# Forming the low half of a split state on GpSimd in a four-layer graph network kernel

## The chip, the cores and the metric

The kernel runs on one core of one Trainium2 chip. A core has a matrix engine (TensorE, PE), a vector engine (VectorE, DVE), an activation engine (ScalarE, ACT), a general engine (GpSimd, POOL) and a queue engine that starts transfers (SyncE, SP). The metric is the time of one execution on the device in microseconds (us); the time of a kernel is the median of its runs.

## The reference

The input `x` is 128 graphs of 64 nodes with 256 features, `adj` a 64x64 weighted adjacency matrix shared by all. Four graph layers follow one another, each with a residual and a layer norm:

```python
x = layernorm(x + L0(x, adj, adj, ...))      # gated graph network, 3 steps
x = layernorm(x + L1(x, adj, Wq, Wk, Wv))    # products of nodes, scaled by adj
x = layernorm(x + L2(x, ..., adj))           # masked attention with 8 heads
x = layernorm(x + L3(x, W, a, beta, adj))    # graph attention with elu
```

The change lies in L0, which is this loop:

```python
h = x
for _ in range(3):
    a = adj @ h                                # a_in and a_out alike
    av = concat([a, a])
    z = sigmoid(lin(av, w3) + lin(h, u3))
    r = sigmoid(lin(av, w4) + lin(h, u3))
    hv = tanh(lin(av, w5) + lin(r * h, u5))
    h = (1 - z) * h + z * hv
```

## The kernel before, in words

The 128 graphs are worked on in 16 groups of 512 tokens (8 graphs). Features lie on the partitions in two halves, f=0 and f=1, so a state such as `h` is two tiles of 128x512 floats.

Matrix products are made in three passes for precision. An operand is split into a high part, rounded to the type fp32r, and a low part, the remainder: `hh` and `hl` of the state `h`, `ah` and `al` of the neighbours' sum `a`. The helper `parts3` multiplies weight high by state high, weight low by state high, and weight high by state low, for both halves: six matmuls, of which the third needs `hl` of f=0 and the sixth `hl` of f=1.

There are three streams in flight at a time: A is L0 of one group, B is L1 and the front of L2 of the group before it, C is the rest of L2 and L3 of the group before that. A table `ORDER`, written by hand, lists the chunks (stream, chunk, step) of one turn of the loop. Every engine walks the same table and does its own share of each chunk in that order; semaphores join the engines. Nothing is reordered when the program runs. These chunks of the table make a step of L0:

- `turn_x` (only ahead of the first step): PE transposes the input into PSUM, ACT copies it to `h` and rounds it to `hh`, DVE forms `hl`; GpSimd copies the input to `x_res` for the residual. In `ORDER` GpSimd's chunk `elu` of stream C (two additions) stands ahead of it.
- `neighbours`: PE multiplies by the adjacency matrix, ACT makes `ah`, DVE makes `al`.
- `gate_u`: PE multiplies `u3` by `hh` and `hl`. It waits for `al`, `hh` and `hl`.
- `gate_r`, `gate_z`, `gate_w`, `gate_v`: the gates; PE's matmuls, ACT's tanh, DVE's products.
- `update`: DVE makes the new state in three instructions for each half (lines 1044, 1047, 1050); ACT rounds each half to `hh` as soon as it is there (line 806); then DVE forms `hl` of the next step (line 1019), after the last step not at all.
- `turn_h`: PE transposes the new state (line 577), ACT copies it to `h_tok` (line 849), which `neighbours` of the next step multiplies (line 521).

Between `update` and the `gate_u` that needs its `hl` there are chunks of the other streams. Lines of other streams that are spoken of: 1178 and 1032 on VectorE, 374, 392, 401 and 407 on GpSimd. GpSimd's share of the loop is small: it copies `x_res`, makes the powers and products of 4 numbers per row for the layer norms, and five additions.

Of the kernel before, what the change touches and what calls it, by code (L numbers as in the profile page):

```python
# [20 lines left out]
F32 = mybir.dt.float32  # L21
F32R = mybir.dt.float32r
ALU = mybir.AluOpType
# [4 lines left out]
STEPS = 3  # L28
# [38 lines left out]
def gnn_kernel(nc, x, adj, w3, w3_b, u3, u3_b, w4, w4_b, w5, w5_b, u5, u5_b, Wq, Wk, Wv,  # L67
# [5 lines left out]
    H = D // P  # L73
# [8 lines left out]
    with ExitStack() as ctx:  # L82
        def sb(name, shape, dt=F32):
            return ctx.enter_context(nc.sbuf_tensor(name, shape, dt))

        def sig(name, per=0):
            return Signal(ctx.enter_context(nc.semaphore(name)), per)
# [33 lines left out]
        h = sb("h", [P, H, GT])  # L121
        hh, hl = sb("hh", [P, H, GT], F32R), sb("hl", [P, H, GT], F32R)
# [75 lines left out]
        hh_ready, hl_ready = sig("hh_ready", STEPS * H), sig("hl_ready", STEPS * H)  # L198
# [56 lines left out]
        def run(chunks, i):  # L255

            for stream, name, n, late in ORDER:
                g = i + {"P": 3, "A": 3, "B": 2, "C": 1}[stream] - late
                if stream == "P" and not first(g):
                    continue  # L260
                if name in chunks and not (isinstance(g, int) and not 0 <= g < GROUPS):
                    chunks[name](g, n)

        def whole_program(eng, chunks):
            for i in range(-3, 1):
                run(chunks, i)
            with eng.Fori(1, GROUPS - 3) as g:
                run(chunks, g)
            for i in range(GROUPS - 3, GROUPS):
                run(chunks, i)  # L270

        def first(g):
            return isinstance(g, int) and g == 0
# [45 lines left out]
        def _(pool):  # L319
# [39 lines left out]
            def turn_x(g, step):  # L359
                if not first(g):  # L360
                    pool.wait_ge(pre1_ready.s, pre1_ready.at(g - 1, 2))
                pool.wait_ge(x_loaded.s, x_loaded.at(g, 16))
                pool.sem_inc(passed_pool.s, 1)
                nc.gpsimd.tensor_copy(x_res[:, :, :], x_in[:, :, :]).then_inc(x_copied.s, 1)

            def norm(g, n, s):
                pool.wait_ge(ln_vareps[s].s, ln_vareps[s].at(g, 2 * n + 2))
                if n == 2 or (n == 0 and not first(g)):
                    pool.wait_ge(ln_out[s].s, ln_out[s].at(g, max(n - 1, 0) * T))
                nc.gpsimd.tensor_tensor(ln_rs[s][:, :], ln_ve[s][:, :], minus_half[:, :], ALU.pow  # L370
                                        ).then_inc(ln_rstd[s].s, 1)
                if (s, n) != (2, 0):
                    pool.wait_ge(ln_rstd[s].s, ln_rstd[s].at(g, n + 1))
                    nc.gpsimd.tensor_tensor(ln_nb[s][:, :], ln_nm[s][:, :], ln_rs[s][:, :], ALU.mult  # L374
                                            ).then_inc(ln_shift[s].s, 1)
# [28 lines left out]
            def elu(g, n):  # L404
                for k in range(2):
                    pool.wait_ge(elu_ready.s, elu_ready.at(g, k + 1))
                    nc.gpsimd.tensor_tensor(pre[:, 2 * k:2 * k + 2, :], pre[:, 2 * k:2 * k + 2, :],  # L407
                                            y3[:, 2 * k:2 * k + 2, :], ALU.add).then_inc(pre4_ready.s, 1)

            whole_program(pool, dict(turn_x=turn_x, stats_x=stats_x, stats_y=stats_y, stats=stats, mix1=mix1, product_q=product_q,  # L410
                                     project=project, elu=elu))

        @block.tensor
# [548 lines left out]
        def _(dve):  # L962
            f32 = lambda ap: ap.bitcast(F32)
            TT = nc.vector.tensor_tensor
# [48 lines left out]
                dve.sem_inc(p_done_dve.s, 1)  # L1013
                dve.wait_ge(p_done_act.s, 1)

            def split_h(g, step):
                for f in range(H):
                    dve.wait_ge(hh_ready.s, hh_ready.at(g, step * H + f + 1))
                    TT(hl[:, f, :], h[:, f, :], f32(hh[:, f, :]), ALU.subtract).then_inc(hl_ready.s, 1)  # L1019

            def turn_x(g, step):
                split_h(g, 0)

            def neighbours(g, step):
                for f in range(H):
                    dve.wait_ge(ah_ready.s, ah_ready.at(g, step * H + f + 1))
                    TT(al[:, f, :], psA[:, f, :], f32(ah[:, f, :]), ALU.subtract).then_inc(al_ready.s, 1)  # L1027
# [12 lines left out]
            def update(g, step):  # L1040
                k = step * H
                for f in range(H):
                    dve.wait_ge(th_ready.s, th_ready.at(g, k + f + 1))
                    TT(th[:, f, :], th[:, f, :], h[:, f, :], ALU.subtract).then_inc(d_ready.s, 1)  # L1044
                    dve.wait_ge(tz_ready.s, tz_ready.at(g, k + f + 1))
                    dve.wait_ge(d_ready.s, d_ready.at(g, k + f + 1))
                    nc.vector.scalar_tensor_tensor(out=th[:, f, :], in0=tz[:, f, :], scalar=1.0, in1=th[:, f, :],  # L1047
                                                   op0=ALU.add, op1=ALU.mult).then_inc(zd_ready.s, 1)
                    dve.wait_ge(zd_ready.s, zd_ready.at(g, k + f + 1))
                    nc.vector.scalar_tensor_tensor(out=h[:, f, :], in0=th[:, f, :], scalar=0.5, in1=h[:, f, :],  # L1050
                                                   op0=ALU.mult, op1=ALU.add).then_inc(hn_ready.s, 1)
                if step < STEPS - 1:
                    split_h(g, step + 1)

            def turn_h(g, step):
                if step < STEPS - 1:
# [140 lines left out]
            def elu(g, n):  # L1197
# [6 lines left out]

            whole_program(dve, dict(
                prep_gates=prep_gates, prep_b_low=prep_b_low, prep_c=prep_c, prep_done=prep_done,
                turn_x=turn_x, neighbours=neighbours, gate_r=gate_r, gate_z=gate_z, update=update, turn_h=turn_h,
                stats_x=stats_x, stats_y=stats_y, stats=stats, turn_y=turn_y, turn_c=turn_c, products_t=products_t, relate=relate, mix1=mix1, residual1=residual1,
                softmax=softmax, divide=divide, project=project, residual2=residual2, logits3=logits3,
                softmax3=softmax3, elu=elu))  # L1210
# [29 lines left out]
```

## Time and profile before

| | before |
|---|---|
| median of 3 runs | 1647.67 us (1646.66 to 1651.08) |
| profiled execution, its own time | 1650.75 us |
| profiled execution, span | 1648.9 us |
| granted TensorE clock, mean | 0.971 of full speed |
| PE busy | 1532.7 us, 93% |
| VectorE busy | 1081.0 us, 66% |
| ScalarE busy | 871.8 us, 53% |
| GpSimd busy | 278.3 us, 17% |
| VectorE at line 1019 (`hl`) | 96 instructions, 74.5 us |

The span is from the first to the last instruction of one profiled execution. Busy is the time in which an engine had an instruction under way; an engine that waits for a semaphore isn't busy. A turn of the loop takes some 96 us, and the span is 16 groups passing through it, with a start and an end in which only some of the streams run. In a row of the timeline, what stands in brackets is the idle time of the engine ahead of the row, and the instruction that ended it.

### The profile page before, as it was taken

The page shows a single profiled execution, that of the slowest core. Times are in us where ns is not written, and L with a number is a line of the kernel's source. Part 1 is how long each engine was busy: PE and PEld are TensorE (multiplying, and loading weights), DVE is VectorE, ACT ScalarE, POOL GpSimd, SP SyncE. Part 2 cuts the span into 40 slices and gives each one's busy share as a digit, 9 for nine tenths or more (in the row PEclk, how much of TensorE's full clock was granted, in tenths as well). Part 3 has the DMA queues.
Part 4 walks back from the last instruction along what each step waited for, and adds up shares of the span by engine and source line. Part 5 has one row for each costly group of instructions (what it writes and reads, how often), then busy time and mean ns, then how long its engine had stood idle before and what let it go on. Part 6 is the DMA issues. An engine that isn't in the chain of part 4 may idle for free.

```text
span 1648.9 us, 28744 instructions
## 1 busy us (share of the span) xinstructions
PE 1532.7 (93%) x11149; PEld 1249.8 (76%) x11149; DVE 1081.0 (66%) x2438; ACT 871.8 (53%) x1568; POOL 278.3 (17%) x293
## 2 busy tenths in 40 slices
PE   7899999999999999999999999999999999999753
PEld 6687777878777787877878787787878778787652
DVE  4454758678585766858576685857668585776643
ACT  4444555555555555555555555555555555555432
POOL 4000111202021120202112021211202121120311
PEclk9899999999999999999999999999999999999785
DMA  4000000000000000000000000000000000000000
GB/s 139 1 14 1 14 2 1 26 1 26 0 25 0 0 25 0 25 0 25 0 0 25 0 25 0 25 0 0 25 0 25 0 25 0 0 13 1 14 14 13
DMA packets 20888, 22.00 MB, mean 13 GB/s; under 512 B 1552, under 2 KB 19728, under 8 KB 20848
## 3 DMA queue, kind: packets, MB, share of 16 engines
q1 hardware_dynamic: 20224, 21.04, 3.9%
q8 instruction: 28, 0.46, 0.1%
q0 software_dynamic: 624, 0.40, 0.1%
q14 instruction: 12, 0.10, 0.0%
HBM read 13.05 MB, written 8.39 MB: 13 GB/s over the span
## 4 chain that ended last, share of the span: by engine, by line
PE 72%; DVE 17%; ACT 7%; issue 3%; POOL 1%; DMA 0%; DVEq 0%; ACTq 0%; SPq 0%; POOLq 0%
PE psA L481 32%; PE psB L481 6%; PE psB L496 5%; PE psA L568 5%; PE psA L521 4%; PE psC L496 3%; DVE th L1047 3%; DVE h L1050 3%; DVE th L1044 3%; PE psB L629 3%; ACT vbd L910 2%; PE psB L587 2%; PE psC L742 2%; PE psB L640 2%; PE psC L481 2%
## 5 line engine op out<-in xcount | busy, mean ns | idle before, releaser
L1044 DVE TENSOR_TENSOR th<-th,h 128x512 f32<-128x512 f32 x96 | 66.0, 688 | 207.7 <-ACT th L836 207.7
L568 PE MATMUL psA<-tr,u5t 128*128 128x512 f32 x384 | 172.5, 592 | 0.0
L407 POOL TENSOR_TENSOR pre<-pre,y 128x512 f32<-128x512 f32 x32 | 41.8, 1324 | 683.5 <-DVE pre L1203 683.5
L836 ACT ACTIVATE th<-psA,bias_h 128x512 f32<-128x512 f32 x96 | 66.0, 688 | 148.2 <-PE psA L568 147.9
L568 PEld LDWEIGHTS psA<-tr,u5t 128*128 128x128 f32 x384 | 71.6, 189 | 71.7 <-issue 69.0
L816 ACT COPY tz<-psA 128x512 f32<-128x512 f32 x96 | 56.1, 584 | 95.0 <-PE psA L481 95.0
L1032 DVE SCALAR_TENSOR_TENSOR tr<-tr,h 128x512 f32<-128x512 f32 x96 | 65.1, 689 | 51.4 <-ACT tr L824 50.9
L521 PE MATMUL psA<-adjT_bd,h_tok 128*128 128x128 f32 x512 | 73.5, 304 | 26.4 <-ACT h_tok L849 26.4
L806 ACT CAST hh<-h 128x512 fp32r<-128x512 f32 x96 | 58.1, 624 | 75.2 <-DVE h L1050 75.2
L824 ACT ACTIVATE tr<-psA,bias_r 128x512 f32<-128x512 f32 x96 | 65.9, 687 | 52.0 <-PE psA L481 51.9
L481 PE MATMUL psA<-hh,u3h 128*128 128x512 f32 x192 | 81.4, 424 | 12.9 <-DVE al L1027 12.0
L830 ACT ACTIVATE tz<-tz,bias_z 128x512 f32<-128x512 f32 x96 | 69.0, 719 | 44.1 <-DVE tz L1038 42.8
L854 ACT ACTIVATE y<-pre,ln_nbC,ln_rsC 128x256 f32<-128x256 f32 x128 | 66.6, 593 | 44.2 <-POOL ln_nbC L374 44.2
L521 PEld LDWEIGHTS psA<-adjT_bd,h_tok 128*128 128x128 f32 x512 | 67.6, 213 | 29.0 <-ACT h_tok L849 27.8
L370 POOL TENSOR_TENSOR ln_rsC<-ln_veC,minus_half 128x4 f32<-128x4 f32 x48 | 48.7, 1015 | 233.6 <-DVE ln_nmC L1080 233.6
L1038 DVE TENSOR_TENSOR tz<-psA,tz 128x512 f32<-128x512 f32 x96 | 66.1, 688 | 30.4 <-PE psA L481 30.3
L1019 DVE TENSOR_TENSOR hl<-h,hh 128x512 fp32r<-128x512 f32 x96 | 74.5, 790 | 16.6 <-ACT hh L806 14.0
L1027 DVE TENSOR_TENSOR al<-psA,ah 128x512 fp32r<-128x512 f32 x96 | 63.4, 684 | 31.6 <-ACT ah L811 31.4
L1095 DVE TENSOR_TENSOR yTl<-psB,yTh 128x512 fp32r<-128x512 f32 x64 | 41.3, 686 | 61.9 <-ACT yTh L873 61.9
L811 ACT CAST ah<-psA 128x512 fp32r<-128x512 f32 x96 | 56.5, 588 | 44.7 <-PE psA L521 41.9
L481 PE MATMUL psA<-ah,w5h 128*128 128x512 f32 x192 | 78.0, 406 | 0.0
L481 PE MATMUL psA<-ah,w3h 128*128 128x512 f32 x192 | 77.6, 404 | 0.1
(239 smaller groups left out, 4578.3 us busy)
## 6 DMA issues: line engine op xcount, KB each, us to landing
x_in<-in_x_dram SPq DMA_DIRECT2D x16, 512.0 KB, 4.1
out_dram<-y SPq DMA_DIRECT2D x16, 512.0 KB, 3.0
probs<-in_L_gnn_w_w_dram SPq DMA_DIRECT2D x2, 512.0 KB, 6.4
y<-in_L_gnn_w_qkv_dram SPq DMA_DIRECT2D x2, 384.0 KB, 9.4
probsT<-in_L_gnn_u_w_dram SPq DMA_DIRECT2D x2, 256.0 KB, 6.4
probsT<-in_L_gnn_w_w_dram SPq DMA_DIRECT2D x1, 512.0 KB, 7.8
pre<-in_L_gnn_Wv_dram SPq DMA_DIRECT2D x1, 256.0 KB, 8.6
pre<-in_L_gnn_Wq_dram SPq DMA_DIRECT2D x1, 256.0 KB, 9.6
```

The lines of the kernel that those rows point to most:

```text
L481: last = nc.tensor.matmul(out, w_[:, c, cols], x_[:, c, :], start=start and n == 0, stop=stop and n == 3 * H - 1, skip_group_check=reopened)
L496: last = nc.tensor.matmul(out, x_[:, c, rows], w_[:, c, cols], start=n == 0, stop=n == 3 * H - 1)
L521: last = nc.tensor.matmul(psA[:, f, t * P:(t + 1) * P], src[:, t, f * P:(f + 1) * P], adjT_bd[:, :], start=True, stop=True)
L568: last = nc.tensor.matmul(dst, u5t[:, c, cols], rh[:, c, :], start=False, stop=(c == H - 1))
L824: nc.scalar.activation(tr[:, f, :], psA[:, f, :], ACT.Tanh, bias=bias_r[:, f:f + 1], scale=0.5).then_inc(tr_ready.s, 1)
L830: nc.scalar.activation(tz[:, f, :], tz[:, f, :], ACT.Tanh, bias=bias_z[:, f:f + 1], scale=0.5).then_inc(tz_ready.s, 1)
L836: nc.scalar.activation(th[:, f, :], psA[:, f, :], ACT.Tanh, bias=bias_h[:, f:f + 1]).then_inc(th_ready.s, 1)
L854: nc.scalar.activation(dst[:, t, :], src[:, t, :], ACT.Identity, bias=ln_nb[s][:, t:t + 1], scale=ln_rs[s][:, t:t + 1]).then_inc(ln_out[s] ...
L1019: TT(hl[:, f, :], h[:, f, :], f32(hh[:, f, :]), ALU.subtract).then_inc(hl_ready.s, 1)
L1032: nc.vector.scalar_tensor_tensor(out=rh[:, f, :], in0=tr[:, f, :], scalar=1.0, in1=h[:, f, :], op0=ALU.add, op1=ALU.mult).then_inc(rh_read ...
L1038: TT(tz[:, f, :], psA[:, f, :], tz[:, f, :], ALU.add).then_inc(zsum_ready.s, 1)
L1044: TT(th[:, f, :], th[:, f, :], h[:, f, :], ALU.subtract).then_inc(d_ready.s, 1)
```

## The change

The instruction that forms `hl` is taken out of VectorE's `turn_x` and `update` and put into GpSimd's, at the same places of `ORDER`. It is the same subtraction of the same tiles, with the same waits for `hh_ready` and the same signal `hl_ready`. In GpSimd's `turn_x` it stands behind the copy to `x_res`. Nothing else is edited; VectorE's lines move by 3 (1044 becomes 1047, 1050 becomes 1053) or by 1 further on.

```diff
@@ gpsimd
                 nc.gpsimd.tensor_copy(x_res[:, :, :], x_in[:, :, :]).then_inc(x_copied.s, 1)
+                split_h(g, 0)
+
+            def split_h(g, step):
+                for f in range(H):
+                    pool.wait_ge(hh_ready.s, hh_ready.at(g, step * H + f + 1))
+                    nc.gpsimd.tensor_tensor(hl[:, f, :], h[:, f, :], hh[:, f, :].bitcast(F32), ALU.subtract
+                                            ).then_inc(hl_ready.s, 1)
+
+            def update(g, step):
+                if step < STEPS - 1:
+                    split_h(g, step + 1)
@@ vector
-            def split_h(g, step):
-                for f in range(H):
-                    dve.wait_ge(hh_ready.s, hh_ready.at(g, step * H + f + 1))
-                    TT(hl[:, f, :], h[:, f, :], f32(hh[:, f, :]), ALU.subtract).then_inc(hl_ready.s, 1)
-
-            def turn_x(g, step):
-                split_h(g, 0)
-
...
-                if step < STEPS - 1:
-                    split_h(g, step + 1)
```

VectorE in the loop, ahead of the second step of a group (`th` and `h` are `update`, `tTl` is stream B's next chunk); before:

```order
317 L1044 TENSOR_TENSOR th<-th,h 128x512
318 L1047 SCALAR_TENSOR_TENSOR th<-tz,th 128x512
319 L1050 SCALAR_TENSOR_TENSOR h<-th,h 128x512
320 L1018 REGISTER_ALU
321 L1019 TENSOR_TENSOR hl<-h,hh 128x512
322 L1018 REGISTER_ALU
323 L1019 TENSOR_TENSOR hl<-h,hh 128x512
324 L1105 TENSOR_TENSOR tTl<-psB,tTh 128x512 x2
```

and of the change:

```order
304 L1047 TENSOR_TENSOR th<-th,h 128x512
305 L1050 SCALAR_TENSOR_TENSOR th<-tz,th 128x512
306 L1053 SCALAR_TENSOR_TENSOR h<-th,h 128x512
307 L1106 TENSOR_TENSOR tTl<-psB,tTh 128x512 x2
308 L1163 ISA
```

The two `hl` instructions are gone from behind the last instruction of `update`, and `tTl` follows it directly.

GpSimd at the start of a turn of the loop (`pre` is stream C's `elu`, `x_res` the copy, `ln_rsA` the layer norm of stream A); before:

```order
60 L407 TENSOR_TENSOR pre<-pre,y 128x512
61 L406 REGISTER_ALU
62 L407 TENSOR_TENSOR pre<-pre,y 128x512
63 L361 ISA
64 L362 ISA
65 L364 COPY x_res<-x_in 128x1024
66 L369 REGISTER_ALU
67 L370 TENSOR_TENSOR ln_rsA<-ln_veA,minus_half 128x4
```

and of the change:

```order
75 L418 TENSOR_TENSOR pre<-pre,y 128x512
76 L361 ISA
77 L362 ISA
78 L364 COPY x_res<-x_in 128x1024
79 L369 ISA
80 L370 TENSOR_TENSOR hl<-h,hh 128x512
81 L369 REGISTER_ALU
82 L370 TENSOR_TENSOR hl<-h,hh 128x512
83 L380 REGISTER_ALU
84 L381 TENSOR_TENSOR ln_rsA<-ln_veA,minus_half 128x4
```

The pair of the first step stands behind the two additions and the copy. The pairs of the other two steps stand further on between small layer norm instructions, where GpSimd has nothing under way when `update` ends.

## Rows read from the trace of the kernel before

**Rows 1.** Busy time, share of the span and instructions of each engine.

```profile
PE 1532.7 (93%) x11149; PEld 1249.8 (76%) x11149; DVE 1081.0 (66%) x2438; ACT 871.8 (53%) x1568; POOL 278.3 (17%) x293
```

**Rows 2.** List of waits, PE: waited for, us in total, times, longest.

```profile
PE psA L481 <- DVE al L1027: 12.0, 15, 0.9
```

**Rows 3.** Instructions of line 401: count, ns min/median/max.

```profile
L401 POOL TENSOR_TENSOR y<-y x32: 1265/1300/1317, 190.6 to 1604.7; 128x512 f32<-128x512 f32 x32
```

**Rows 4.** Timeline, behind the update ahead of step three: start, us, engine, line.

```profile
628.95 0.62 ACT L806 CAST hh<-h 128x512 fp32r<-128x512 f32 x1 [1.50 <-DVE h L1050]
630.75 1.07 ACT L849 COPY h_tok<-psA 128x512 f32<-128x512 f32 x2
631.87 2.05 PE L521 MATMUL psA<-adjT_bd,h_tok 128*128 128x128 f32 x16 [1.76 <-ACT h_tok L849]
634.43 0.50 PE L481 MATMUL psA<-hh,u3h 128*128 128x512 f32 x1
```

**Rows 5.** Timeline, update ahead of the second step, three engines.

```profile
681.60 0.62 ACT L806 CAST hh<-h 128x512 fp32r<-128x512 f32 x1 [0.56 <-DVE h L1050]
682.27 0.69 DVE L1047 SCALAR_TENSOR_TENSOR th<-tz,th 128x512 f32<-128x512 f32 x1
683.00 0.69 DVE L1050 SCALAR_TENSOR_TENSOR h<-th,h 128x512 f32<-128x512 f32 x1
683.75 0.66 PE L577 MATMUL psA<-ident,h 128*128 128x128 f32 x4 [0.23 <-DVE h L1050]
```

**Rows 6.** Timeline of GpSimd beside VectorE at two places, and two line summaries.

```profile
L1178 DVE TENSOR_TENSOR e<-e,adj x16: 425/426/958, 226.2 to 1623.7; 128x256 f32<-128x256 f32 x16
1561.88 2.40 POOL L392 TENSOR_TENSOR y<-y,beta_bc 128x1024 f32<-128x1024 f32 x1 [4.00 <-PE psB L587]
1563.60 0.96 DVE L1178 TENSOR_TENSOR e<-e,adj 128x256 f32<-128x256 f32 x1
667.94 1.28 DVE L1032 SCALAR_TENSOR_TENSOR tr<-tr,h 128x512 f32<-128x512 f32 x2
668.09 0.59 POOL L374 TENSOR_TENSOR ln_nbC<-ln_nmC,ln_rsC 128x4 f32<-128x4 f32 x1
L374 POOL TENSOR_TENSOR ln_nbC<-ln_nmC,ln_rsC x32: 200/201/682, 209.7 to 1643.4; 128x4 f32<-128x4 f32 x32
```

**Rows 7.** Timeline, the first step of a group in the loop.

```profile
656.47 2.62 POOL L407 TENSOR_TENSOR pre<-pre,y 128x512 f32<-128x512 f32 x2 [44.53 <-DVE pre L1203]
659.04 1.03 POOL L364 COPY x_res<-x_in 128x1024 f32<-128x1024 f32 x1
659.18 2.04 DVE L1019 TENSOR_TENSOR hl<-h,hh 128x512 fp32r<-128x512 f32 x2
659.46 1.32 ACT L811 CAST ah<-psA 128x512 fp32r<-128x512 f32 x2
661.88 0.50 PE L481 MATMUL psA<-hh,u3h 128*128 128x512 f32 x1 [0.85 <-DVE al L1027]
663.14 0.39 PE L481 MATMUL psA<-hl,u3h 128*128 128x512 f32 x1
```

**Rows 8.** Timeline, start of the program, group 0.

```profile
16.99 0.40 PE L481 MATMUL psA<-hl,u3h 128*128 128x512 f32 x1
17.69 0.39 PE L481 MATMUL psA<-hl,u3h 128*128 128x512 f32 x1
17.14 1.04 POOL L364 COPY x_res<-x_in 128x1024 f32<-128x1024 f32 x1 [0.21 <-POOL vbd L353]
34.30 1.15 ACT L806 CAST hh<-h 128x512 fp32r<-128x512 f32 x2
```

**Rows 9.** Two loop turns (busy by engine, PEclk granted), and a timeline row.

```profile
276.00:372.00 96.00, 92.94 (x694) 75.99 (x694) 66.75 (x152) 53.77 (x97) 16.61 (x16) 1.00 0.04 12
372.00:469.00 97.00, 94.26 (x694) 77.39 (x694) 66.48 (x152) 53.42 (x97) 16.51 (x16) 0.98 0.04 11
438.30 3.21 PE L521 MATMUL psA<-adjT_bd,h_tok 128*128 128x128 f32 x16 [1.76 <-ACT h_tok L849]
```

## What the change should do to the time

> **What bounds the kernel now.** I read the page first, then the list of waits, then the timeline of one loop turn engine by engine. The page's busy line [rows 1] shows TensorE (PE) at 93% of the span and GpSimd (POOL) at 17%: only what makes PE stand still moves the time, and GpSimd seems to have room for 96 more instructions. The list of waits tells where PE stands still. Its wait for `al` is 12.0 us over 15 places [rows 2]; 13 of these are the same place, the first step of groups 3 to 15, at 0.85 to 0.86 us each. The timeline shows the other two places of a turn, both behind `update`: PE waits 1.76 us for `h_tok` before the third step and 0.23 us for `h` before the second [rows 4, 5]. In both, the last thing waited for is VectorE's (DVE) final instruction of `update`, L1050 of the second half (f=1): PE waits on it directly in [rows 5]; in [rows 4] ScalarE (ACT) must make `hh` of it first, then works through its queue to `h_tok`. Whatever delays that L1050 is paid in full; PE takes its instructions in order and all else of the turn is chained to PE.
>
> **What the change moves.** 96 subtractions leave DVE, and each of its later instructions may come that much earlier; of these only `al` of the first step is waited for by PE (below). On GpSimd a two-input operation on 128x512 floats takes 1.30 us in the median, 1.27 at least [rows 3]; no row shows one with the rounded output type. I take 1.30 and keep 1.27 as the lower bound, and as the upper 2.4, what GpSimd needs for twice the elements [rows 6]. The Trainium skill (Perfetto Trace Analysis, GPSIMD Engine Instruction) warns that a GpSimd span is unreliable and wants start-to-start spacing. The two adds of [rows 7] start at 656.47 and the copy behind them at 659.04, which by that rule is 1.285 each; the sum below would be about 0.5 us less.
>
> *Second and third step.* `hl` of f=0 may start when `hh` of f=0 is there: 681.60 + 0.62 = 682.22 [rows 5]. DVE was past its `update` when it formed `hl`. GpSimd isn't behind it: it starts while DVE still has L1047 and L1050 of f=1 to do (682.27 and 683.00). Both of these take two tensors from SBUF, and so does the subtraction. What then happens, [rows 6] show: GpSimd's two-input add ran from 1561.88 to 1564.28; DVE's L1178, also with two SBUF tensors, was issued at 1563.60 and took 0.96 instead of its median 0.426, ending 0.28 behind GpSimd. DVE stood until GpSimd's whole instruction was through; 0.28 is then what 256 elements need, so 512 need 0.55. [Rows 7] have it again: the first `hl`, issued under the GpSimd copy, ended after it, and the pair took 2.04 where `update`'s instructions of that size take 0.69 each. The other way round, GpSimd's small multiplication at 668.09 waited for DVE's L1032 and slipped in between that and the next, back-to-back L1032 [rows 6]: 0.59 for an instruction of 0.20 in the median. So GpSimd gets in even where DVE leaves no gap.
>
> Two orders are possible. GpSimd first: it holds 682.25 to 683.55, L1047 ends at 684.10, L1050 0.73 later at 684.83 instead of 683.69, 1.14 late. DVE first: L1047 is through at 682.96, GpSimd then streams 1.1 to 1.3 us, to 684.06 to 684.26, and L1050 ends 0.55 later, 684.61 to 684.81: 0.92 to 1.12 late. I take 1.0. The bounds are 0 (GpSimd gets in only after L1050) and 1.3 (a whole GpSimd instruction). PE's second half of `turn_h` [rows 5] and, in the other step, `hh`, `h_tok` and `neighbours` [rows 4] move by as much. `hl` itself isn't late: f=1 follows `hh` of f=1 and is there about 2 us after L1050, while `gate_u` starts 5.5 us after it (628.9 to 634.43, [rows 4]); and DVE's next instructions with two SBUF tensors come only when it is done. There are 32 such updates (16 groups, two each). In group 0's first, ACT makes both `hh` in one go from 34.30, which is after `update` [rows 8], so 31 count: **31 x 1.0 = +31 us** (0 to 40).
>
> *First step.* Now DVE does `hl` from 659.18 and is held up by the copy, so `al` comes late and PE starts `gate_u` at 661.88 [rows 7]. Afterwards DVE has nothing ahead of `al`: the first of the two `ah` is there at about 660.1, its `al` 0.7 later, and PE, free at 661.03 by the row and feeding a little earlier, starts near 660.85. But `gate_u` wants `hl` too, f=0 in its third and f=1 in its sixth matmul. GpSimd's adds and copy end at 660.07 [rows 7]; `hl` follows at 661.37 and 662.67. The sixth matmul stands 1.26 behind the first (661.88 to 663.14) and the third 0.70 before the sixth (16.99 to 17.69 in [rows 8]). So the third would stand at 661.41: just met. The sixth would stand at 662.11 and waits until 662.72. Before, it was at 663.14; so 0.42 is won, less 0.1 for the slower feed after a stop (from first to third 0.56, not two times 0.23): 0.3. In groups 0 to 2 there is no such wait to win. **13 x 0.3 = -3.9 us** (-11.1, the whole wait, to 0). Cover for the rest: DVE's `al` and statistics there take at most one SBUF tensor.
>
> *Start.* In group 0 GpSimd first sets up constants and parameter loads; its copy is at 17.14 to 18.18 [rows 8]. `hl` then comes at 19.5 and 20.8, but PE uses it at 16.99 and 17.69 [rows 8]: 20.85 - 17.69 = **+3.2 us** once (3 to 5); nothing else runs there that could take it up.
>
> *Clock.* One turn in three (4 of 12) has a granted clock of 0.98 instead of 1.00 [rows 9]. Behind the 1.76 us gap, `neighbours` then runs at the lower of the two levels (1.2 instead of 2.4 GHz): 3.21 instead of 2.05 us [rows 4, 9], 1.16 more. With that gap 1.0 us longer, and 0.23 grown to 1.2 in the other step, more turns should have it. Bounds: none of the 8 others, or two in every turn (20 x 1.16 = 23). I take half of the 8: **+5 us**.
>
> Sum: 31 - 3.9 + 3.2 + 5 = **+35.3 us**. The profiled execution took 1650.75 (span 1648.9), so it would take 1686; it lay 3.1 above the median of the runs, 1647.67. Against the median: **1683 us**. The likeliest case by itself, with 0.85 to 1.2 a step and 0 to 14 for the clock, is 1670 to 1702.
>
> **The rivals.**
> *No hold-out, no change:* GpSimd waits through DVE's pair and takes the port after L1050. Then -3.9 + 3.2, **1647 us**. `hl` would still be in time (two instructions of 1.3 from 628.92 end at 631.5, needed from 635.0). For it: the row of L1178 has GpSimd in first, whereas here the two ask within 0.1 us of one another. Against it: the multiplication at 668.09 got in between two DVE instructions. The Trainium skill (Advanced Engine Details and Errata, VectorE Performance Modes) names GpSimd and the two-port modes of VectorE as what blocks each other, and `update`'s instructions, at about an element a cycle, are not such; read so, it gives this rival. The trace disagrees with that reading, by the 0.96 us of L1178 [rows 6]. In the Trainium skill, SBUF — State Buffer (Who interferes with whom) adds instructions with two SBUF inputs, against which the second to issue waits for the whole of the first; by that, too, L1050 is late by about 1 us. 13 in 100.
> *Faster:* no hold-out, and `hl` met in the first step because GpSimd's adds run a little earlier: the whole 0.85 goes. -11.1 + 3.2, **1640 us**. It decides from the point where `hl` of f=1 lands by 662.1, 0.6 us earlier than my sum. The three GpSimd instructions ahead of it speak against. 5 in 100.
> *Dearer subtraction:* 2.4 us for the rounded output. About 2.1 a step (65), the sixth matmul of the first step at 664.9 (13 x 1.9 = 25), 5.4 at the start, 14 for the clock: **1757 us**. It decides from a subtraction of about 1.6 us on, where the first step loses instead of winning. No row speaks for it, and none against. 6 in 100.
>
> **How the numbers follow.** The forecast case has 76 in 100. Range: 1656 (hold-outs of 0.3 us, or partly taken up elsewhere) to 1708 (1.3 a step and 14 for the clock); it leaves out the three rivals. About 0.3%, 5 us, is what a measurement of this kernel can tell from no change. Faster by more: 5 in 100; within: 13; slower: 82.
>
> **What would show it.** DVE's L1047 or L1050 of f=1 (new line numbers 1050 and 1053) at 1.2 to 1.9 us instead of 0.69, in the second and third step alone; PE's wait before the second half of `turn_h` near 1.2 and before `neighbours` near 2.8 us; no wait for `al` in the first step, but one for `hl` inside `gate_u`; a wait of some 3 us for `hl` at 17 us; more turns with a granted clock under 1.00. I am wrong if these DVE instructions stay at 0.69, or GpSimd's `hl` isn't 1.3 us long where it runs alone.

## The result, and the profile after

| | before | after |
|---|---|---|
| median of the compared runs | 1647.16 us (1646.48 to 1651.08, 4 runs) | 1691.77 us (1690.03 to 1693.46, 4 runs) |
| profiled execution, its own time | 1650.75 us | 1693.46 us |
| its span | 1648.9 us | 1691.6 us |
| granted TensorE clock, mean | 0.971 | 0.960 |

After over before is 1.0266 [1.0246, 1.0285]: the changed kernel is slower, by 44.6 us between the medians. The forecast was 1683 us, 1656 to 1708.

The page of after, busy time of each engine (answers to [rows 1]):

```profile
PE 1553.5 (92%) x11149; PEld 1261.3 (75%) x11149; DVE 1045.4 (62%) x2342; ACT 871.8 (52%) x1568; POOL 415.7 (25%) x389
```

PE executes the same 11149 matmuls and is busy 20.8 us longer; the rest of the span's 42.7 us must be waiting. The list of waits of after, for PE: waited for, us in total, times, longest (answers to [rows 2]):

```profile
PE psA L588 <- DVE h L1053: 38.2, 37, 2.3
PE psA L532 <- ACT h_tok L860: 27.1, 17, 1.8
PE psA L492 <- POOL hl L370: 7.1, 15, 3.1
...
PE psA L492 <- DVE al L1030: 0.8, 2, 0.5
```

The same list of before has, beside the wait for `al` [rows 2]:

```profile
PE psA L521 <- ACT h_tok L849: 26.4, 17, 1.8
PE psA L577 <- DVE h L1050: 12.8, 23, 1.4
```

The wait for `al` has gone from 12.0 to 0.8. A wait for GpSimd's `hl` stands in its place, and the wait of `turn_h` for `h` has tripled, from 12.8 us over 23 places to 38.2 over 37.

The reason stands in the timeline of after, first around the `update` ahead of a third step, VectorE, GpSimd, ScalarE and PE (start, us, engine, line, with `...` where rows are left out; answers to [rows 4]):

```profile
643.87 0.69 DVE L1050 SCALAR_TENSOR_TENSOR th<-tz,th 128x512 f32<-128x512 f32 x1
...
643.90 1.79 POOL L370 TENSOR_TENSOR hl<-h,hh 128x512 fp32r<-128x512 f32 x1 [15.57 <-ACT hh L817]
...
644.60 1.65 DVE L1053 SCALAR_TENSOR_TENSOR h<-th,h 128x512 f32<-128x512 f32 x1
...
644.98 0.66 PE L588 MATMUL psA<-ident,h 128*128 128x128 f32 x4
...
646.28 0.62 ACT L817 CAST hh<-h 128x512 fp32r<-128x512 f32 x1 [2.46 <-DVE h L1053]
...
646.30 0.66 PE L588 MATMUL psA<-ident,h 128*128 128x128 f32 x4 [0.67 <-DVE h L1053]
...
648.08 1.07 ACT L860 COPY h_tok<-psA 128x512 f32<-128x512 f32 x2
...
649.20 3.48 PE L532 MATMUL psA<-adjT_bd,h_tok 128*128 128x128 f32 x16 [1.83 <-ACT h_tok L860]
```

GpSimd's `hl` of f=0 begins at 643.90, 0.03 us behind VectorE's L1050, and ends at 645.69. Undisturbed it takes 1.25 to 1.30 us, so about 0.5 of its 1.79 is waiting, under L1050. VectorE's next and last instruction of `update` begins at 644.60 and ends only at 646.25, 0.56 behind GpSimd: 1.65 us instead of 0.69. `hh`, the second half of `turn_h` (646.30; its first half is the row at 644.98), `h_tok` and `neighbours` follow it. And `neighbours` takes 3.48 us instead of 2.05.

The same around the `update` ahead of a second step of after (answers to [rows 5]):

```profile
700.65 1.79 POOL L370 TENSOR_TENSOR hl<-h,hh 128x512 fp32r<-128x512 f32 x1 [3.97 <-ACT hh L817]
...
701.35 1.64 DVE L1053 SCALAR_TENSOR_TENSOR h<-th,h 128x512 f32<-128x512 f32 x1
...
703.04 0.66 PE L588 MATMUL psA<-ident,h 128*128 128x128 f32 x4 [1.19 <-DVE h L1053]
```

PE's wait has grown from 0.23 to 1.19. Over the whole run, lines 1050, 1053 and 370 of after (count: ns min/median/max; the last answers to [rows 3]):

```profile
L1050 DVE SCALAR_TENSOR_TENSOR th<-tz,th x96: 691/692/695, 35.6 to 1562.6; 128x512 f32<-128x512 f32 x96
L1053 DVE SCALAR_TENSOR_TENSOR h<-th,h x96: 691/692/1646, 36.4 to 1563.3; 128x512 f32<-128x512 f32 x96
L370 POOL TENSOR_TENSOR hl<-h,hh x96: 1254/1292/1797, 18.1 to 1538.1; 128x512 fp32r<-128x512 f32 x96
```

and line 1053 in the table of groups of instructions (busy us, mean ns of one, idle us before):

```profile
L1053 DVE SCALAR_TENSOR_TENSOR h<-th,h 128x512 f32<-128x512 f32 x96 | 95.8, 998 | 3.3
```

L1050 is never held (695 ns at most), L1053 is, in 31 of its 96 places: its mean is 998 ns against a median of 692, 29.4 us in all, or 0.95 us for each of the 31 places, as many as the prediction counted. GpSimd's subtraction takes 1.25 to 1.30 us where nothing is in its way.

PE in the first step of a group and at the start of the program (answers to [rows 7] and [rows 8]):

```profile
676.84 2.05 PE L532 MATMUL psA<-adjT_bd,x_in 128*128 128x128 f32 x16 [0.24 <-ACT h L808]
...
679.58 0.50 PE L492 MATMUL psA<-hh,u3h 128*128 128x512 f32 x1
...
681.36 0.50 PE L492 MATMUL psA<-hl,u3h 128*128 128x512 f32 x1 [0.28 <-POOL hl L370]
...
19.41 0.50 PE L492 MATMUL psA<-hl,u3h 128*128 128x512 f32 x1 [3.15 <-POOL hl L370]
...
21.18 0.63 PE L492 MATMUL psA<-hh,u3h 128*128 128x512 f32 x1
21.60 0.63 PE L492 MATMUL psA<-hh,u3l 128*128 128x512 f32 x1
```

In the loop `gate_u` (line 492) starts without a wait and stops once, for `hl` of f=1, by 0.28 us. At the start of the program PE stops for 3.15 us, and a little behind that stop its matmuls start up to 0.43 us apart instead of 0.23.

Where PE's extra busy time lies shows in the same table for the matmuls of `neighbours` on `h_tok`. In before:

```profile
L521 PE MATMUL psA<-adjT_bd,h_tok 128*128 128x128 f32 x512 | 73.5, 304 | 26.4 <-ACT h_tok L849 26.4
```

and in after:

```profile
L532 PE MATMUL psA<-adjT_bd,h_tok 128*128 128x128 f32 x512 | 85.7, 337 | 27.1 <-ACT h_tok L860 27.1
```

12.2 of the 20.8 us are these 512 matmuls. Two such blocks of after, with the granted clock over each (columns of the windows: busy PE, PEld, DVE, ACT, POOL, then PEclk; the windows hold the block at 649.20 above and a clean one at 947.49), and one turn of the loop (answers to [rows 9]):

```profile
649.20:652.70 3.50, 3.50 (x24) 3.38 (x30) 1.64 (x4) 0.59 (x1) 0.00 (x0) 0.57 0.00 0
947.49:949.54 2.05, 2.05 (x24) 1.93 (x26) 1.18 (x4) 0.59 (x1) 0.00 (x0) 1.00 0.00 0
576.00:675.00 99.00, 94.70 (x696) 77.20 (x694) 64.48 (x146) 53.77 (x97) 25.14 (x22) 0.98 0.04 11
```

In the first, PE is for most of the time at the lower of its two levels (1.2 GHz), in the second at the upper (2.4 GHz). Of the 12 loop turns of after, 10 show 0.97 or 0.98 and only 2 show 1.00; before, 8 of 12 showed 1.00.

### The profile page after: what moved, and what is told of

It is laid out like the page before. It is cut to its first block, busy times and chain, and to the rows that moved or that the text cites. A ratio compares the mean times of both kernels' runs of the same rounds, so it can differ in the third digit from the quotient of the medians.

```text
span 1691.6 us, 28792 instructions
## 1 busy us (share of the span) xinstructions
PE 1553.5 (92%) x11149; PEld 1261.3 (75%) x11149; DVE 1045.4 (62%) x2342; ACT 871.8 (52%) x1568; POOL 415.7 (25%) x389
## 4 chain that ended last, share of the span: by engine, by line
issue 45%; PE 26%; POOL 14%; DVE 11%; ACT 3%; POOLq 0%; DVEq 0%; ACTq 0%
PE psA L492 13%; POOL hl L370 5%; POOL pre L418 2%; PE psB L492 2%; PE psB L507 2%; POOL y L403 2%; PE psA L532 2%; PE psC L507 2%; POOL ln_rsC L381 1%; DVE h L1053 1%; PE psA L579 1%; DVE pre L1123 1%; DVE ln_stC L1069 1%; DVE ln_stB L1069 1%; POOL ln_rsB L381 1%
## 5 line engine op out<-in xcount | busy, mean ns | idle before, releaser
L370 POOL TENSOR_TENSOR hl<-h,hh 128x512 fp32r<-128x512 f32 x96 | 138.1, 1445 | 382.7 <-ACT hh L817 382.7
L532 PE MATMUL psA<-adjT_bd,h_tok 128*128 128x128 f32 x512 | 85.7, 337 | 27.1 <-ACT h_tok L860 27.1
L532 PEld LDWEIGHTS psA<-adjT_bd,h_tok 128*128 128x128 f32 x512 | 79.8, 246 | 29.6 <-ACT h_tok L860 28.4
L1053 DVE SCALAR_TENSOR_TENSOR h<-th,h 128x512 f32<-128x512 f32 x96 | 95.8, 998 | 3.3
L588 PE MATMUL psA<-ident,h 128*128 128x128 f32 x384 | 58.7, 282 | 38.2 <-DVE h L1053 38.2
L492 PE MATMUL psA<-hl,u3h 128*128 128x512 f32 x192 | 78.9, 411 | 7.1 <-POOL hl L370 7.1
L588 PEld LDWEIGHTS psA<-ident,h 128*128 128x128 f32 x384 | 42.8, 141 | 50.9 <-DVE h L1053 42.1
```

Source lines behind the costliest of these rows:

```text
L370: nc.gpsimd.tensor_tensor(hl[:, f, :], h[:, f, :], hh[:, f, :].bitcast(F32), ALU.subtract).then_inc(hl_ready.s, 1)
L492: last = nc.tensor.matmul(out, w_[:, c, cols], x_[:, c, :], start=start and n == 0, stop=stop and n == 3 * H - 1, skip_group_check=reopened)
L532: last = nc.tensor.matmul(psA[:, f, t * P:(t + 1) * P], src[:, t, f * P:(f + 1) * P], adjT_bd[:, :], start=True, stop=True)
L588: last = nc.tensor.transpose(dst[:, t, f * P:(f + 1) * P], h[:, f, t * P:(t + 1) * P], ident[:, :])
```

## Experiments

The theory to test: GpSimd's subtraction, which reads two tensors from SBUF, holds out VectorE's last instruction of `update` until all of it is through, PE pays that, and the longer stop costs clock as well. The rivals: GpSimd's `hl` is itself too late for `gate_u`; or the first step or the start makes the loss; or less work on VectorE moves something else.

**1. GpSimd starts only after `update`.** As after, but GpSimd waits for VectorE's new `h` of both halves.

```diff
             def update(g, step):
                 if step < STEPS - 1:
+                    pool.wait_ge(hn_ready.s, hn_ready.at(g, step * H + H))
                     split_h(g, step + 1)
```

> The changed kernel, but GpSimd waits for the whole update (both halves of h) before it forms hl for the second and third step; the same 96 subtractions stay on GpSimd. Theory (GpSimd's subtraction holds VectorE's last instruction of update): that instruction is back at 0.69 us in all 96 places, its 29.4 us of excess are gone, most of the extra half-rate clock with them, and 1.3 us later hl is still in time; left are the win in the first step (some 0.4 us x 13) and the loss at the start (3.2 us): 1643 to 1650 us. Rival (the longer way of hl over a slower engine is what costs): hl comes later than in the changed kernel, so the time is 1692 us or more.

Measured: 1646.24 us (1643.14 to 1648.04, 10 runs) beside 1648.58, a ratio of 0.9982 [0.9973, 0.9992]. The timeline of this kernel at the place shown above (line 1054 is `update`'s last instruction):

```profile
629.48 0.69 DVE L1054 SCALAR_TENSOR_TENSOR h<-th,h 128x512 f32<-128x512 f32 x1
...
630.33 2.50 POOL L370 TENSOR_TENSOR hl<-h,hh 128x512 fp32r<-128x512 f32 x2 [17.12 <-DVE h L1054]
```

and that line over the whole run:

```profile
L1054 DVE SCALAR_TENSOR_TENSOR h<-th,h x96: 691/692/693, 36.3 to 1517.2; 128x512 f32<-128x512 f32 x96
```

The same 96 subtractions on the same engine, the first of a pair now behind `update` instead of within it, and the loss is gone. PE's wait for `h` is 12.9 us, before 12.8, and that for `hl` 6.9 over 15 places, in after 7.1 over 15: though `hl` comes later here, PE waits no longer for it. That rules out a late `hl` as the cause. VectorE has the same 96 instructions fewer as in after, so the lighter VectorE isn't the cause either.

**2. Only the first step's `hl` on GpSimd.** As after, with `update`'s part back on VectorE.

```diff
@@ gpsimd
-            def update(g, step):
-                if step < STEPS - 1:
-                    split_h(g, step + 1)
@@ vector, end of update
+                if step < STEPS - 1:
+                    split_h(g, step + 1)
```

> GpSimd forms hl in the first step alone; VectorE does the second and third step as before. Theory: no hold-out, all VectorE update instructions at 0.69 us; 13 x 0.3 to 0.45 won, 3.2 lost at the start: 1643 to 1648 us. Rival (the first step, where hl stands behind three other GpSimd instructions and PE waits for it, carries a good part of the loss): over 1655 us.

Measured: 1647.91 us (12 runs), 0.9991 [0.9982, 1.0]. The first step's gain and the start's loss cancel to within what can be told.

**3. Only the later steps' `hl` on GpSimd.** As after, with `turn_x`'s part back on VectorE.

```diff
@@ gpsimd, turn_x
                 nc.gpsimd.tensor_copy(x_res[:, :, :], x_in[:, :, :]).then_inc(x_copied.s, 1)
-                split_h(g, 0)
@@ vector
+            def turn_x(g, step):
+                split_h(g, 0)
```

> GpSimd forms hl in the second and third step alone; VectorE does the first step as before. Theory: the whole hold-out (29 us) and the clock (7 to 14 us) are here, with neither the win of the first step nor the loss at the start: 1684 to 1692 us. Rival (loss in the first step): under 1665 us.

Measured: 1694.83 us (1687.13 to 1697.38, 5 runs), 1.0283 [1.0268, 1.0298], 2.8 us above the expected range. The whole loss is in this half of the change. Two places of its timeline (line 1057 makes `th`, 1060 the new `h`):

```profile
639.24 0.69 DVE L1057 SCALAR_TENSOR_TENSOR th<-tz,th 128x512 f32<-128x512 f32 x1
...
639.27 1.79 POOL L369 TENSOR_TENSOR hl<-h,hh 128x512 fp32r<-128x512 f32 x1 [15.57 <-ACT hh L816]
...
639.97 1.64 DVE L1060 SCALAR_TENSOR_TENSOR h<-th,h 128x512 f32<-128x512 f32 x1
...
695.03 1.29 POOL L369 TENSOR_TENSOR hl<-h,hh 128x512 fp32r<-128x512 f32 x1 [4.00 <-ACT hh L816]
...
695.11 1.76 DVE L1057 SCALAR_TENSOR_TENSOR th<-tz,th 128x512 f32<-128x512 f32 x1 [0.21 <-DVE th L1054]
```

Both orders that the prediction weighed occur. At 639 VectorE was first, and its next instruction is held. At 695 GpSimd was first by 0.08 us, and the held one is L1057, 1.76 us. Summed over their 96 each, L1060 is 18.0 us and L1057 12.5 us above the undisturbed 0.692: 30.5 together, against 29.4 in after. The order decides which instruction is held; VectorE loses about as much by either. PE's wait for `h` is 40.8 us here, in after 38.2.

**4. The delay alone, without GpSimd.** As before, with an idle addition on VectorE ahead of `update`'s last instruction of f=1, in the first two steps.

```diff
+        scr = sb("scr", [P, 928])
+        tz_flat = tz[:, :, :].rearrange("p h n -> p (h n)")
...
+                    if f == 1 and step < STEPS - 1:
+                        TT(scr[:, :], tz_flat[:, 0:928], tz_flat[:, 0:928], ALU.add)
                     dve.wait_ge(zd_ready.s, zd_ready.at(g, k + f + 1))
```

> The kernel before, with hl on VectorE, and one more VectorE instruction (an addition of 928 elements a row from tz to a scratch tile that nobody reads) ahead of the last instruction of update in the first two steps, so that this comes some 0.95 us later without any GpSimd work. Theory (what the change costs is only that this instruction is late, with the clock that follows): 32 x 0.95 = 30 us, and 7 to 14 us of half-rate clock: 1682 to 1692 us, near the changed kernel. Rival (the lateness is hidden, and the cost lies in GpSimd's work itself): under 1660 us.

Measured: 1695.56 us (1690.17 to 1701.7, 4 runs), 1.0281 [1.0257, 1.0306], granted clock 0.960 as in after. That is 3.6 us above the expected range; the addition took 1.12 us instead of the 0.95 it was sized for. Its line (ns min/median/max):

```profile
L1052 DVE TENSOR_TENSOR scr<-tz x32: 1115/1118/1122, 32.8 to 1540.7; 128x928 f32<-128x928 f32 x32
```

and two of PE's waits:

```profile
PE psA L579 <- DVE h L1054: 37.3, 37, 2.3
PE psA L523 <- ACT h_tok L851: 26.8, 17, 1.8
```

About 1.1 us more on VectorE at this place gives the waits (37.3 over 37 places, after 38.2 over 37), the clock and nearly the time of the changed kernel, with GpSimd as before. PE's busy time is 1554.0, after 1553.5: the lateness by itself is enough for the clock's share, and nothing on GpSimd is needed for it.

**5 and 6. What GpSimd's instruction does to VectorE.** As after, but in `update`'s place GpSimd writes zeros to `hl`, or copies `hh` to it; both leave the remainder out of the second and third steps.

```diff
@@ gpsimd, update (experiment 5; the waits for hh_ready stay)
-                    split_h(g, step + 1)
...
+                        nc.gpsimd.memset(hl[:, f, :].bitcast(F32), 0.0).then_inc(hl_ready.s, 1)
@@ gpsimd, update (experiment 6; the waits for hh_ready stay)
-                    split_h(g, step + 1)
...
+                        nc.gpsimd.tensor_copy(hl[:, f, :], hh[:, f, :].bitcast(F32)).then_inc(hl_ready.s, 1)
```

Expected of the zeros:

> The changed kernel, but in the second and third step GpSimd fills hl with zeros instead of forming the remainder (which is left out there); same waits, same places, same tiles. The filling reads nothing. Theory (VectorE's second input and GpSimd's reads go through the same way in): VectorE's last instruction of update stays at 0.69 us, 1643 to 1650 us. Rival (any GpSimd instruction that touches the tiles at that time holds VectorE up, 0.3 to 0.5 us of it by its own length of some 0.55): 1658 to 1668 us.

Expected of the copy:

> The changed kernel, but in the second and third step GpSimd copies hh to hl instead of forming the remainder (which is left out there): one input of 512 elements, some 0.55 us, instead of two in 1.3. Theory (VectorE stands as long as the rest of the GpSimd instruction takes): VectorE's last instruction of update takes 1.0 to 1.1 us instead of 1.65 in the second half, 31 x 0.35 = 11 us in all, and 0 to 10 us for the clock: 1656 to 1668 us. Rival (the hold-out is a fixed cost of two engines meeting): 1685 to 1692 us, as in the changed kernel.

Measured, the zeros: 1647.18 us (10 runs), 0.9992 [0.9982, 1.0001]. Their timeline ahead of the third step:

```profile
633.50 0.69 DVE L1053 SCALAR_TENSOR_TENSOR th<-tz,th 128x512 f32<-128x512 f32 x1
...
633.60 0.53 POOL L378 MEMSET hl<- 128x512 f32 x1 [15.65 <-ACT hh L820]
...
634.22 0.69 DVE L1056 SCALAR_TENSOR_TENSOR h<-th,h 128x512 f32<-128x512 f32 x1
```

and `update`'s last instruction over the whole run:

```profile
L1056 DVE SCALAR_TENSOR_TENSOR h<-th,h x96: 691/691/694, 38.6 to 1521.8; 128x512 f32<-128x512 f32 x96
```

GpSimd's instruction lies wholly under VectorE's L1053, and neither is longer for it. The copy: 1659.63 us (1657.06 to 1660.67, 4 runs), 1.0063 [1.0048, 1.0079]. Its timeline:

```profile
633.35 1.05 POOL L378 CAST hl<-hh 128x512 fp32r<-128x512 f32 x1 [15.66 <-ACT hh L820]
...
633.96 0.98 DVE L1056 SCALAR_TENSOR_TENSOR h<-th,h 128x512 f32<-128x512 f32 x1
```

and the same line in the table of groups:

```profile
L1056 DVE SCALAR_TENSOR_TENSOR h<-th,h 128x512 f32<-128x512 f32 x96 | 75.3, 785 | 3.3
```

The copy reads one tensor, takes 0.61 us where nothing is in its way, and holds L1056 by 0.29 us (8.9 us over 31), a little less than the 0.3 to 0.4 us expected. So it isn't GpSimd being busy that holds VectorE: it is a GpSimd instruction that reads, one tensor being enough, and for as long as it runs. The Trainium skill (SBUF — State Buffer, Who interferes with whom) has this rule: a VectorE instruction with two SBUF inputs contends with a GpSimd instruction that reads SBUF, and not with one that only writes. The traces agree: 1.65 us beside the subtraction, 0.98 beside the copy, 0.69 beside the zeros.

**7. The kernel before, with GpSimd's copy to `x_res` later.** The prediction read a hold-out in before, too: the copy ran over VectorE's `hl` of the first step [rows 7]. Here it moves from `turn_x` to `gate_u` of GpSimd's first step; `hl` stays on VectorE throughout.

```diff
-            def turn_x(g, step):
+            def gate_u(g, step):
+                if step:
+                    return
```

> The kernel before, hl on VectorE everywhere, but GpSimd's copy to x_res moved from the start of the first step to the place of its gate_u, 8 us later. Theory (the same hold-out, seen before the change: VectorE's first hl stood until that copy was through): the two hl take 0.69 each, al comes 0.7 us earlier, and of PE's wait of 0.85 us in 13 groups 0.2 stay: 1648 - 9 = 1639 us. Rival (these hl are slow for another reason, as their place right behind hh): no change, 1648 us.

Measured: 1637.36 us (1634.76 to 1637.46, 5 runs) beside 1647.41, 0.9926 [0.9913, 0.994]. The pair of `hl` that took 2.04 us in [rows 7] takes 1.28, the copy now takes 1.50 instead of 1.03, and PE's wait for `al` has gone from the loop (0.2 us a place was expected to stay). The timeline:

```profile
653.17 1.28 DVE L1021 TENSOR_TENSOR hl<-h,hh 128x512 fp32r<-128x512 f32 x2
...
661.85 1.50 POOL L366 COPY x_res<-x_in 128x1024 f32<-128x1024 f32 x1
```

and the wait for `al` in PE's list:

```profile
PE psA L483 <- DVE al L1029: 1.0, 2, 0.5
```

**8. The change with both hold-outs and the start avoided.** Experiment 1, and GpSimd's first-step `hl` ahead of its copy, and group 0's first-step `hl` on VectorE.

```diff
             def turn_x(g, step):
                 if not first(g):
+                    split_h(g, 0)
...
-                split_h(g, 0)
@@ vector
+            def turn_x(g, step):
+                if first(g):
+                    for f in range(H):
+                        dve.wait_ge(hh_ready.s, hh_ready.at(g, f + 1))
+                        TT(hl[:, f, :], h[:, f, :], f32(hh[:, f, :]), ALU.subtract).then_inc(hl_ready.s, 1)
```

> GpSimd forms hl in all three steps, in the second and third only when the whole of update is done, in the first ahead of its copy to x_res instead of behind it; the first step of group 0 alone stays on VectorE. Theory: no hold-out; in the first step hl lands at about 1.3 and 2.6 us behind GpSimd's two additions, 1.0 us earlier than in the changed kernel, so that PE finds it there and the whole wait of 0.85 us in 13 groups is gone; no loss at the start: 1648 - 11 = 1637 us. Rival (the copy isn't what makes hl late in the first step, as hh comes too late for more): 1642 us or more.

Measured: 1636.9 us (1635.17 to 1637.54, 5 runs), 0.9925 [0.9912, 0.9939]. PE no longer waits for `hl`, and for `al` 1.0 us in all. It is as fast as experiment 7, which doesn't have the change at all. What is won in both is the 0.85 us ahead of `gate_u`, 13 times; whether `hl` is then formed on VectorE or on GpSimd makes no difference that these runs show. No run combines the two; each removes the same wait.

## Why the prediction was right, and where it missed

The mechanism was the one forecast: GpSimd holds VectorE's last instruction of `update`, and PE pays. The clock's term was far too small, and one place of PE's wait was wrong. The terms against the profiled pair, whose span grew by 42.7 us, with every stretch of PE's time in the trace counted once:

| term | forecast | measured |
|---|---|---|
| second and third step | +31 | +28.9: PE's waits for `h` (38.2 - 12.8) and `h_tok` (27.1 - 26.4), and `turn_h` busy +2.8 |
| first step and start | -0.7 | -0.3: first steps in the loop -5.7, start +5.4 |
| clock | +5 | +13.1: `neighbours` on `h_tok` busy +12.2, `gate_u` of the third step +0.9 |
| the rest of PE's rows | none | +1.0 |
| sum | +35.3 | +42.7 |

**Second and third step: right in mechanism and size, wrong in where PE waits.** The hold-out is 0.95 us a place against a forecast of 1.0, inside 0 to 1.3. In the second step PE waits for all of it (0.23 to 1.19). In the third step the prediction put all of it into the wait before `neighbours`, near 2.8 us. That place moved only from 1.76 to 1.83; the delay shows up 2.9 us earlier, ahead of `turn_h`'s second half. In before, both halves ran as one block:

```profile
628.60 1.09 PE L577 MATMUL psA<-ident,h 128*128 128x128 f32 x8
```

There the second half starts 0.49 us behind the first, in after 1.32 behind it (644.98 to 646.30): 0.83 later. Of that 0.67 shows as a wait; the rest shows as busy time, as the two halves no longer overlap (0.66 and 0.66 instead of 1.09). This is the +2.8 us of `turn_h` in the table. It isn't the clock's: around this place the granted clock was 0.97 (646 to 649 us of after), and in experiment 6 `turn_h` was busy as long (59.0 us, after 58.7) though `neighbours` was not (72.4, after 85.7). With the 0.07 before `neighbours`, 0.90 of 0.95 us is paid in the third step too, so "paid in full" was nearly right.

**First step: right, and a little undersized.** `al` no longer ends a wait, the sixth matmul waits for `hl`, the third doesn't: as forecast. The matmul behind the sixth stands 4.86 us behind the start of `neighbours` (676.84 to 681.70); before it stood 5.27 behind (658.10 to 663.37). That is 0.41 a place, forecast 0.3. The whole 0.85 was to be had, as experiments 7 and 8 show, but not behind the copy.

**Start: right in its wait, not in what follows it.** The stops are 3.15 us and 0.26 more, forecast 3.2. The sum had no term for the slower matmuls behind them, 2.0 us more: from 19.4 to 24.0 us the granted clock was 0.65. First step and start together are -0.3 us in the profiled pair and -0.0009 of the time by experiment 2, -1.5 us (-3.0 to 0); both fit the forecast's -0.7, which owes that in part to luck, since the gain and the loss were both too small.

**Clock: mis-sized.** The term was +5 us for half of the 8 clean turns (those at a granted clock of 1.00) at 1.16 us each. Counted one by one from 244 us on in before, 5 of 14 third-step blocks of `neighbours` took 2.9 to 3.7 us; in after 12 of 14 took 3.4 to 3.8. So nearly every turn is hit, not half of the clean ones, and each such block loses about 1.5 us, not 1.16 (twelve of a mean 3.56, less 2.05). The term priced the longer stop with the one row of a shorter stop that it had, and took the middle of the remaining turns, though its own bound of 23 allowed more. Experiment 4 shows that lateness on VectorE is enough for it: with 1.1 us there, `neighbours` is busy 85.4 us, after 85.7, before 73.5, and 13 of 14 blocks are hit. But the stops don't settle by themselves which turns are hit: in the profiled execution of experiment 3, with stops like those of after (0.66 and 1.82), it is every other one, 7 of 14, and in experiment 1, with the stops of before, 2 of 14 instead of 5. What decides it stays open, and so the exact size of this term.

**The range.** By the cases named beside them, with the first step and the start as in the sum, the upper end of the range comes to 1701 us instead of 1708, and the likeliest case to 1673 to 1698 instead of 1670 to 1702. The measured 1691.77 lies inside either way.

**Rivals.** "No hold-out" would have kept L1053 at 0.69; it is 1.65. The dearer subtraction fell with its first row: the rounded output costs nothing beyond 1.25 to 1.30 us. In the faster rival `hl` of f=1 was to land by 662.1 of before's time; it is waited for in each of the 13 first steps of groups 3 to 15.

## What to carry to other kernels

Before an instruction is given to an engine with low busy share, look at what the two engines execute in the same microsecond. Here a VectorE instruction with two inputs from SBUF was held by a GpSimd instruction that reads two tensors or one, and not by one that only writes; 0.95 us on the last instruction of a chain was lost 31 times. Where such an instruction isn't urgent, let it wait for the end of the other engine's chain: one wait turned 1.0266 into 0.9982. And look for the same hold-out in the kernel that is there already: moving one copy gave 0.9926, and the best form of the change, 0.9925, is no faster than that.

## What the runs showed of the hardware

- GpSimd gets in between two VectorE instructions that follow back to back, in all 31 places of after: it waited through the one under way and ran ahead of the next (643.90 and 644.60 above). VectorE's being first did not protect its second instruction.
- The held VectorE instruction of 512 elements ended 0.54 to 0.56 us behind GpSimd's end, whichever order: 645.69 and 646.25 in after, 696.32 and 696.87 in experiment 3, 634.40 and 634.94 in experiment 6.
- Writing zeros from GpSimd (0.53 us) beside VectorE cost neither of them anything.
- A stop of 1.83 us behind one of 0.67 was followed by the lower clock level in 12 of 14 turns of after, but in 7 of 14 of experiment 3; one of 1.76 alone in 5 of 14 of before and 2 of 14 of experiment 1.
